# Other order of setup, turns, picks, first scores and early maxima in an attention and expert FFN kernel

### What does this kernel compute?

```python
def attn(x):                          # x + attention, then x + MLP
    q, k, v = split(ln(x, ln1_g, ln1_b) @ w_in.T + b_in)
    scores = q @ k.T / sqrt(16)
    allowed = (idx % 8 == 0)[:, None] | (idx[:, None] == idx[None, :])
    x = x + softmax(where(allowed, scores, -inf)) @ v @ w_out.T + b_out
    return x + gelu(ln(x, ln2_g, ln2_b) @ w1.T + b1) @ w2.T + b2
def ffn(x):                           # one of 8 experts for each row
    top1 = argmax(x @ gate_W.T + gate_b)
    base = x @ wi_W.T + wi_b
    return relu(base + x @ lora_A[top1].T @ lora_B[top1].T) @ wo_W.T + wo_b
x = layernorm(x + attn(x))
x = layernorm(x + ffn(x))
```

### What was edited?

- Setup: the weight groups are taken in another order; on VectorE the K, V and Q weights come before the constant row, and each first use waits for its own weights instead of all for six. The bias sums of the MLP (8 products) are two steps of four beside chunks 5 and 6, no longer one piece before group 10. Groups 10 to 13 stand within the first two items; one raw weight tile lies in another place.
- Turns: in the projection and the tail the second turn of an M block stands between the halves of "dn"; in the attention the turns, gate and "pi" are at other items, and "pi" of an F block in the tail is in its own first item.
- Picks: the 12 vector steps are four parts of three, instead of two of six. The normalisation of an F block is two parts of two tiles.
- First scores: step 0 of each batch's attention is in the last item of the projection, and one maximum with it.
- Maxima ahead of the attention come in twos, at fixed items, on two pairs of banks in turn; 12 for each batch (before: 12 for the first, 16 for the others), and one beside the first scores.

```diff
-EARLY = 2 * MPP
 LEAD = MPP + MPP // 2
+EARLY = LEAD
...
-    def after(k, f):
+    def after(k, f, at):
 
         if k < 0:
             return
+        what = BLOCKS[k][0]
         if f == 2:
             put(("la", k))
-        elif f == 4:
+        if what == "M" and f == at:
             put(("lb", k))
-        elif f == 5:
+        if what == "F" and f in (3, 4):
+            put(("lf", k, f - 3))
+        if f == (at + 1 if what == "M" else 5):
             put(("st", k))
...
-            now = {0: (6, 7), 1: (8, 9), 2: (10,), 3: (11,), 4: (12,), 5: (13,)}
+            now = {0: (5, 6, 7), 1: (8, 9)}
             for j in range(9):
                 piece(*todo.pop(0))
                 for g in now.get(j, ()):
                     put(("wt", g))
-                for s in {5: [("l2a", k)], 6: [("l2b", k)], 7: [("tn", k, 0)], 8: [("tn", k, 1), ("pa", b, CHUNKS[4])]}.get(j, []):
+                for s in {5: [("l2a", k), ("bi", 0)], 6: [("l2b", k), ("bi", 1), ("tn", k, 0)], 7: [("tn", k, 1)],
+                          8: [("pa", b, CHUNKS[4])]}.get(j, []):
                     put(s)
-            for j in range(MEND, GROUPS):
-                extra[j - MEND] = [("wt", j)]
+            weights = {0: (10, 11), 1: (12, 13)}
+            for g in range(MEND, GROUPS):
+                weights[2 + g - MEND] = (g,)
             share = [3, 2, 3, 2, 3, 2]
-            early = LEAD
+            twos = (10, 12, 14, 16, 17, 19)
...
+            twos = (16, 17, 24, 25, 32, 33)
...
+            for g in weights.get(j, ()):
+                put(("wt", g))
+            if usual == "F" and f == 7:
+                put(("pi", ready))
             down(0)
+            if usual == "M" and f == 7:
+                put(("tn", ready, 1))
+            if j == n - 1:
+                put(("sc", b, 0, 0))
+                mx(b)
             down(1)
             put(("ev", i))
             if b and j == 7:
-                put(("tn", k + 1, 0))
+                put(("tn", ready, 0))
             if now:
                 piece(*now.pop(0))
             if b and j == 7:
-                put(("tn", k + 1, 1))
+                put(("tn", ready, 1))
             while now:
                 piece(*now.pop(0))
-            after(k - 1, f)
-            rows_in(k, f, 7)
             for s in extra.get(j, []):
                 put(s)
+            if usual == "M":
+                for s in {0 if j >= FT else 2: [("l2l", ready)], 3: [("l2a", ready)], 4: [("l2b", ready)],
+                          6: [("tn", ready, 0)]}.get(f, []):
+                    put(s)
+            elif usual == "F":
+                for s in {2: [("tn", ready, 0)], 3: [("tn", ready, 1), ("xw", ready)], 4: [("ga", ready)],
+                          5: [("pick", ready, 0), ("pick", ready, 1)], 6: [("pick", ready, 2), ("pick", ready, 3)]}.get(f, []):
+                    put(s)
+            after(k - 1, f, 5)
+            rows_in(k, f, 7)
             if ended is None and not todo:
                 ended = j
             if ended is not None:
                 if j == ended + 1:
                     put(("stx", b, CHUNKS[-1]))
-                if j in (ended + 2, ended + 4, ended + 6):
-                    put(("kld", b, (j - ended) // 2 - 1))
-                d = j - ended - 5
-                if d >= 0 and (mine[0] < early) and (d % 3 != 2 or n - j <= early - mine[0]):
+                if j in (ended + 2, ended + 4, ended + 10):
+                    put(("kld", b, (ended + 2, ended + 4, ended + 10).index(j)))
+                if j in twos:
+                    mx(b)
                     mx(b)
                 if j == n - 4:
                     put(("mt", b, 0))
                     put(("mtd", b, 0))
-            if not (b and j < FT):
-                if BLOCKS[ready][0] == "M":
-                    for s in {0 if j >= FT else 2: [("l2l", ready)], 3: [("l2a", ready)], 5: [("l2b", ready)], 6: [("tn", ready, 0)],
-                              7: [("tn", ready, 1)]}.get(f, []):
-                        put(s)
-                else:
-                    for s in {3: [("tn", ready, 0)], 4: [("tn", ready, 1), ("xw", ready)], 5: [("ga", ready)],
-                              6: [("pick", ready, 0), ("pick", ready, 1)], 7: [("pi", ready)]}.get(f, []):
-                        put(s)
-        assert mine[0] == early, mine
+        assert mine[0] == EARLY + 1, mine
...
-            if p and kk == (1 if len(blocks) == 2 else 3):
+            if p and kk == 1:
...
-        s, hook = 0, []
-
-        ahead = 2 if len(blocks) == 2 else 0
+        s, hook = 1, []
+
+        places = [(0, 2, 4, 7)] * 2 if len(blocks) == 2 else [(0, 2, 3, 7), (0, 1, 3, 7), (1, 2, 4, 7)]
         for quarter in range(4 * n):
+
+            ahead = min(2, quarter // 2) if len(blocks) == 2 else 0
             while s < STEPS_B and s * 4 * n <= (quarter + ahead) * STEPS_B:
                 step(s)
                 s += 1
             i, part = FT * blocks[0] + quarter // 4, quarter % 4
             k, f = i // FT, i % FT
             ready = k + 1
+            at = places[k - blocks[0]]
             if part == 0:
                 put(("up", i, 0))
             elif part == 1:
                 put(("up", i, 1))
                 pending.append(i)
-                after(k - 1, f)
+                after(k - 1, f, 4)
                 rows_in(k, f, 6)
+                if f == at[2] + 1:
+                    put(("pick", ready, 1))
+                if f == at[2] + 2:
+                    put(("pick", ready, 3))
             elif part == 2:
                 down(0)
-                hook = {0: [("tn", ready, 0)], 2: [("tn", ready, 1), ("xw", ready)], 4: [("ga", ready)], 7: [("pi", ready)]}.get(f, [])
+                hook = dict(zip(at, ([("tn", ready, 0)], [("tn", ready, 1), ("xw", ready)], [("ga", ready)], [("pi", ready)]))).get(f, [])
+                taken = bool(hook)
+                if hook and hook[0][0] == "pi" and alone and alone[0][0][0] == "mt":
+                    turned_out(s, False)
                 for one in hook:
                     put(one)
                 if not hook:
-                    turned_out(s, hook)
+                    taken = turned_out(s, False)
             else:
                 put(("ev", i))
-                turned_out(s, hook)
+                turned_out(s, taken)
                 down(1)
-                if f == 4:
+                if f == at[2]:
                     put(("pick", ready, 0))
-                if f == 5:
-                    put(("pick", ready, 1))
+                if f == at[2] + 1:
+                    put(("pick", ready, 2))
...
+                if f == 0 and BLOCKS[k][0] == "F" and k != first:
+
+                    down(0)
+                    put(("pi", k))
+                    put(("up", i, 1))
+                    down(1)
+                else:
+                    put(("up", i, 1))
+                    down(0)
+                    if k == first and f == 7:
+                        put(("tn", k + 1, 1))
+                    down(1)
                 put(("ev", i))
-                after(ended, f)
                 for s in extra.get(f, []):
                     put(s)
+                after(ended, f, 4)
 
         chain = out_chain(b)
         items(first, {0: [("l2l", middle)] + chain[0], 1: chain[1], 2: chain[2], 3: chain[3], 4: [("l2a", middle)],
-                      5: [("ld", middle), ("l2b", middle)], 6: [("tn", middle, 0)], 7: [("tn", middle, 1)]}, first - 1)
+                      5: [("ld", middle), ("l2b", middle)], 6: [("tn", middle, 0)]}, first - 1)
         items(middle, {0: [("ld", third)], 3: [("tn", third, 0)], 4: [("tn", third, 1), ("xw", third)], 5: [("ga", third)],
-                       6: [("pick", third, 0), ("pick", third, 1)], 7: [("pi", third)]}, first)
-        items(third, {2: [("la", middle)], 4: [("lb", middle)], 5: [("tn", last, 0)], 6: [("tn", last, 1), ("xw", last), ("ga", last)],
-                      7: [("pick", last, 0), ("pick", last, 1), ("pi", last)]}, -1)
+                       6: [("pick", third, 0), ("pick", third, 1)], 7: [("pick", third, 2), ("pick", third, 3)]}, first)
+        items(third, {1: [("la", middle)], 3: [("lb", middle)], 4: [("tn", last, 0)], 5: [("tn", last, 1), ("xw", last)],
+                      6: [("ga", last), ("pick", last, 0), ("pick", last, 1)], 7: [("pick", last, 2), ("pick", last, 3)]}, -1)
...
+        _at = 0 if _s[2] * MPP + _s[3] < EARLY and _s[3] % 2 else MX
+        _banks = [_at, _at + 1]
...
+                elif what == "lf":
                     k = LN[("la", a[0])]
                     pool.wait_ge(rstd_done, k + 1)
                     y = rows[ROW_OF[a[0]]]
-                    for i in range(CT):
+                    for i in range(AT * a[1], AT * a[1] + AT):
...
+                for k in (0, 1, 3, 4, 2):
+                    group(k)
...
+                elif part == 1:
...
-                    return
```

(114 more changed lines are left out.)

28 lines of the change are left out of this document (12 added, 16 removed).

### What did one profiled run look like?

How to read it: one execution, slowest core, us unless ns; L and a number is a source line. 1 busy time by engine, 2 the same in 40 slices (tenths; PEclk the granted TensorE clock), 3 DMA queues, 4 the chain that set the end, 5 groups by cost and what they waited for, 6 DMA issues and landing times.

```text
span 1514.1 us, 26426 instructions
## 1 busy us (share of the span) xinstructions
PE 1426.0 (94%) x10167; PEld 1071.3 (71%) x10167; DVE 837.3 (55%) x1792; ACT 725.7 (48%) x1071; POOL 649.9 (43%) x533
## 2 busy tenths in 40 slices
PE   6889899999999999999999999999998999999888
PEld 5678555678878666568878765667887865557777
DVE  7756576646556465544646456552664637663242
ACT  3444455553434555554444455455354455555433
POOL 2654321338734413145764331324874432133555
PEclk9999899999999999999999999999999999999999
DMA  6573123215651223112682113210556112310100
GB/s 220 175 191 74 37 49 74 53 49 194 194 118 43 59 53 62 39 42 96 205 198 69 51 40 61 64 42 28 189 188 150 44 42 55 63 25 29 42 15 28
DMA packets 91393, 130.50 MB, mean 86 GB/s; under 512 B 8314, under 2 KB 68180, under 8 KB 88148
## 3 DMA queue, kind: packets, MB, share of 16 engines
q1 hardware_dynamic: 91268, 128.82, 31.2%
HBM read 68.08 MB, written 60.57 MB: 85 GB/s over the span
## 4 chain that ended last, share of the span: by engine, by line
PE 75%; DVE 10%; POOL 4%; SPq 3%; DMA 3%; issue 3%; ACT 2%; POOLq 0%; DVEq 0%; ACTq 0%
PE ps L1506 18%; PE ps L1507 15%; PE ps L1508 15%; PE ps L1686 9%; PE ps L1675 6%; PE ps L1660 5%; DVE mx L1384 2%; PE ps L1734 2%; PE ps L1756 2%; PE ps L1722 2%; POOL rows L992 1%; DMA k_d<-kst 1%; PE ps L1692 1%; DMA kslot<-ones_d 1%; SPq L796 1%
## 5 line engine op out<-in xcount | busy, mean ns | idle before, releaser
L1384 DVE TENSOR_REDUCE mx<-ps 128x2 f32<-128x1024 f32 x256 | 313.2, 1223 | 257.9 <-PE ps L1660 242.9
L1115 ACT ACTIVATE prob<-ps 128x1024 f32<-128x1024 f32 x256 | 261.8, 1023 | 155.0 <-PE ps L1675 154.7
L1007 POOL TENSOR_TENSOR hid0l<-gel,hid0h 128x512 fp32r<-128x512 f32 x86 | 112.5, 1308 | 230.2 <-ACT hid0h L1157 230.2
L1007 POOL TENSOR_TENSOR hid1l<-gel,hid1h 128x512 fp32r<-128x512 f32 x85 | 110.8, 1304 | 229.5 <-ACT hid1h L1157 229.4
L1007 POOL TENSOR_TENSOR hid2l<-gel,hid2h 128x512 fp32r<-128x512 f32 x85 | 111.2, 1308 | 220.6 <-ACT hid2h L1157 220.6
L1149 ACT ACTIVATE gel<-ps,cols 128x512 f32<-128x512 f32 x128 | 88.2, 689 | 186.3 <-PE ps L1508 177.8
L1686 PE MATMUL ps<-prob,vals 128*32 128x256 f32 x2048 | 165.4, 395 | 0.0
L1151 ACT ACTIVATE gel<-ps 128x512 f32<-128x512 f32 x128 | 76.5, 597 | 178.5 <-PE ps L1756 178.5
L1675 PE MATMUL ps<-qslot,kslot 50*128 50x256 f32 x1024 | 130.3, 333 | 6.6 <-ACT prob L1115 6.6
L1675 PEld LDWEIGHTS ps<-qslot,kslot 50*128 50x128 f32 x1024 | 77.2, 187 | 72.2 <-issue 47.4
L1660 PE MATMUL ps<-kslot,qslot 48*128 48x512 f32 x512 | 109.7, 425 | 9.4 <-DVE mx L1384 5.9
(11 more groups left out here) (244 smaller groups left out, 3930.1 us busy)
## 6 DMA issues: line engine op xcount, KB each, us to landing
k_d<-kst SPq DMA_DIRECT2D x192, 128.0 KB
kslot<-k_d SPq DMA_DIRECT2D x64, 384.0 KB
xin<-in_L_attn_x SPq DMA_DIRECT2D x32, 256.0 KB, 4.2
rows<-xs_d SPq DMA_DIRECT2D x16, 512.0 KB, 5.8
y_d<-rows SPq DMA_DIRECT2D x15, 512.0 KB, 3.1
rows<-y_d SPq DMA_DIRECT2D x15, 512.0 KB, 4.3
out<-rows SPq DMA_DIRECT2D x15, 512.0 KB, 4.4
xs_d<-xin SPq DMA_DIRECT2D x28, 256.0 KB, 2.7
```

What stands on the lines that cost most here:

```text
L1007: nc.gpsimd.tensor_tensor(hid[i % RING][1][:], gel[i % 2][:], hid[i % RING][0][:], ALU.subtract).then_inc(lo_done, 1)
L1115: nc.scalar.activation(prob[(n - 1) % 2][:].rearrange("p e i q -> p (e i q)"), ps[:, 0:2, :].rearrange("p a n -> p (a n)"), ACT.Exp).then_ ...
L1384: nc.vector.tensor_reduce(best[:, :, j % NQ], ps[:, MX:MX + 2, :], AX.X, ALU.max).then_inc(maxr_done, 1)
```

### How fast was the old version?

| | |
|---|---|
| median of 3 runs | 1518.51 us (1518.29 to 1728.65) |
| profiled execution: its own time | 1515.91 us |
| profiled execution: span | 1514.1 us, mean granted clock 0.987 |
| PE busy | 1426.0 us (94%) |
| DVE busy | 837.3 us (55%) |
| ACT busy | 725.7 us (48%) |
| POOL busy | 649.9 us (43%) |

### What did the forecast say?

The prediction took the tensor engine to bound the kernel and summed 7 + 5 + 4 + 3 + 3 + 1 = 23 us of gain, so 1518.5 - 23 = 1495.5 us; it predicted 1496 us, range 1480 to 1512 us.

### Did it help?

Change in run time: -4.4%.

The changed kernel takes 1452.57 us (median of 4 runs, 1452.28 to 1455.2) against 1518.4 us: 65.8 us less; the ratio over the fast runs is 0.9559 with a 95% interval of 0.9538 to 0.958. That is nearly three times the forecast gain of 23 us, and outside the range of 1480 to 1512 us. Of the four runs of the kernel before, the one of 1728.65 us was a slow one, and without it their median is 1518.29 us.

A forecast was written before the change was run, and what follows sets the result against it.

The forecast's parts named there:

- At most 88 us of gaps, and the clock, can be won: Whole kernel: TensorE busy 1426.0 of 1514.1 us, so only gaps of at most 88 us and lowered-clock cost can be won.
- The start gives about 7 us: Start, 20 to 60 us: split bias sums and four weight groups behind the first item give about 7 us with some clock.
- Picks in four parts and the turn put off: 5 us, and 4 us of clock: Turn of the picked part: 5 of 6.4 us of wait come back, and about 4 us of lowered clock behind the picks.
- First scores: 3 us: Attention starts: placing the first scores in the projection gives 3 us; scores waited 6.6 us for the exponential.
- Maxima: 3 of 5.9 us: Maxima on alternating banks give 3 of the 5.9 us that they waited for the reduction before.
- The tail's 4.6 us stay, as its output chain is not reordered: Tail: 4.6 of the 10.9 us that turned tiles waited for normalised rows stay, its output chain not being reordered.
- 1 us from the halves around the turns: Turned tiles waiting for normalised rows: the halves around the turns give 1 us more.
- The other side (1525 us), two reductions of 1.22 us in a row in the way of normalisations: Vector-heavy stretches: two maxima per item put two reductions before needed normalisations and splits; longer-waiting turns outweigh the gain, 1525 us.

### Why was the prediction wrong?

The direction was right and the size was not: 23 us forecast, 65.8 us measured. The main cause of the gain is the order of the small steps of VectorE and GpSimd (normalisations, picks, the copies out of the turned banks) and of TensorE's own turns and gate against them: with that order alone as before, the kernel took 1493.62 us, 41.0 us more than the changed one. Second come the row maxima that run ahead of the attention, now in pairs and fewer: with them as before it took 1469.28 us, 16.7 us more.

The step that failed is how the sum was made. It took the rows of named waits of TensorE, 5 to 11 us each, as the stock to win from, and gave each part of the change a share of one row. Three terms were far too small by it: 3 us for the maxima (16.7 measured), nothing for the tail's wait (8.1 us for the one move that removed it), and 1 us for the moved turns (4.2 us in the M blocks, and up to 12.3 us in the attentions of three blocks). Point by point:

- *At most 88 us of gaps, and the clock, can be won.* The total stayed under this bound, but not all of the gain came from what it counts. The idle time fell by 41.5 us, and TensorE's busy time by 22.0 us with the same 10167 matmuls, of which the clock is at most 9.5 us (an estimate from mean clock and span of both). Busy time holds more than the matmuls' own: a full matmul behind a group of small ones takes 0.50 us in place of 0.39.
- *The start gives about 7 us.* No gain shows in the time. With the old setup the kernel took 1452.37 against 1452.57 us. In the traces its first activation comes 4.1 us later, and two blocks on 1.1 us of that are left: 1.5 us go to weight groups that the changed kernel does two items later, and 3.4 us to a single item that waited for a load, 12.62 against 9.17 us. Kernels with the new setup have that item at 9.4 to 13.2 us, so what the setup is worth without it is open, up to 4.5 us (1.1 + 3.4).
- *Picks in four parts and the turn put off: 5 us, and 4 us of clock.* The wait fell from 6.4 to 0.2 us, but the new order is not what it took for the larger part. With picks, gate and turns in their old order only the tail's 2.5 us of it came back; at the first attention neither the 3.8 us nor the lowered clock did. The clock fell to 0.50 there again with the maxima and the first scores as before and the picks as changed, and the last block before that attention was 42.6 us long, against 31.7 in the changed kernel and 44.7 before. In that kernel TensorE didn't wait for the pick there either. So either part of the change alone removes the 3.8 us of wait, while most of the block's length and the 4 us of clock belong to maxima and first scores. The picks were not undone alone.
- *First scores: 3 us.* The size can't be told from the time: 2.1 us measured, with 1454.71 us when they are undone, within scatter. At the two attention starts where they act that trace is 7.1 us longer, after the attention has spent half of what the last projection block saves; other stages, which that edit doesn't touch, were 6 us shorter. The wait for the exponential fell by 4.8 us, and 2.0 us of it came back.
- *Maxima: 3 of 5.9 us.* 16.7 us measured. A maximum alone in an item makes it 0.63 us longer, the second of two 0.21 us. Before, a later projection had 16 lone ones, after it has six pairs. The 0.4 us that pairing saves each time, 10.1 us for 24 pairs, and most of the 0.63 us of each maximum that is no longer there are in no row of waits, only in the distance between items. The wait that this term was about, for a reduction, fell from 5.9 to 3.0 us; it is 4.8 us with the maxima as before and 6.2 us with only the order as before, so the order did more to it than the banks.
- *The tail's 4.6 us stay, as its output chain is not reordered.* They went, with 13.0 us in the tail in all. The chain is as before, but the reciprocal root that follows it stood behind a finished block's normalisation of 4.83 us on GpSimd, and that is now in two parts with the root between them. With this undone alone the kernel took 1460.63 us, 8.1 us more. The wait names VectorE, but VectorE itself was idle for 10.45 us, released by GpSimd's root, and the prediction didn't follow it there.
- *1 us from the halves around the turns.* The last item of the later projections' middle M blocks, 4.25 or 4.8 us before, takes 3.55 us, and 4.25 with the old order: 0.7 us each, six times. In the two attentions of three blocks the old order costs 6.9 and 5.4 us. In the first of them TensorE idled 5.6 us in place of 1.2, with no single wait above 1.4 us (the longest was the turn of the maxima, for the bank of the turn before it), and its clock fell to 0.97 in one block. The two attentions' 12.3 us are more than the largest row of waits, 10.9 us.
- *The other side (1525 us), two reductions of 1.22 us in a row in the way of normalisations.* It did not come. The two reductions ran in 2.36 us ahead of the next block's sums, and TensorE waited 0.8 us in all in the three blocks around them.

What stays open: how the 41.0 us split among picks, turns and attention places, beyond the 8.1 us of GpSimd's normalisations that were run alone; the stages give only where they fall. Also open is how much of the maxima's 16.7 us needs the second pair of banks.

### What carries over to other kernels?

When one engine is nearly always busy, don't bound a reordering by its named waits: measure the distance between equal landmarks (here one activation for each item) and compare items that differ in one step, as that shows the price of a lone small matmul and of every wait too short for a row. For a wait that does show, follow it back one engine further and ask what stands ahead of the needed step in that engine's order; work that nobody waits for, such as a finished block's normalisation, belongs behind it or in pieces. A term that is taken from one visible wait needs its own run: here the wait for the pick closed at the first attention without the new order of the picks. And a start that ends 4.1 us earlier can be worth nothing in the end, if an item behind it waits for a load.

### What did the runs show of the hardware?

- A copy or cast of 128x128 on VectorE took 0.23 us alone and up to 1.24 us beside a GpSimd step, a `tensor_scalar` tile of 128x256 0.40 us and up to 2.495 us. GpSimd off the critical path lengthened the very step that TensorE was waiting for.
- These small matmuls were cheaper in company: two of 48 rows between full ones cost an item 0.63 us, four cost 0.84 us. The Trainium skill, "TensorEngine Tiling (Array Packing)", section "Key Properties", says that changing the tiling mode drains TensorE. The longer first matmul behind each group (0.50 against 0.39 us) fits that, but no run here changed the row count alone.
- A wait of 3.85 us on TensorE at the first attention of the kernel before, and one of 4.71 us in the tail with the normalisations undone, were each followed by 5 us at a granted clock of 0.50, which is 1.2 GHz.
- One item of the very first block, its fifth, took between 9.1 and 13.2 us from kernel to kernel, also where the edit lay far behind it: 12.62 us in the changed kernel, 9.36 us with the first scores undone, with a wait for VectorE's split of 3.04 against 1.29 us. VectorE in turn stood idle until a 512 KB load had landed, in the changed kernel and then with the first scores undone:

```profile
82.25 1.41 DVE L1302 BATCH_NORM_STATS2 stats<-x1in 128x6 f32<-128x256 f32 x4 [4.34 <-DMA x1in<-x_d]
78.70 1.40 DVE L1299 BATCH_NORM_STATS2 stats<-x1in 128x6 f32<-128x256 f32 x4 [2.61 <-DMA x1in<-x_d]
```

From issue to landing that load took 6.9 us in the first and 5.2 us in the second; it took 6.4 to 6.9 us in the four kernels with the item above 12 us, and 5.2 to 5.7 us in the four with it under 10 us. This moves the whole time by up to 4 us, and makes differences of 2 us between such kernels uncertain. Why the load takes longer in some of them is open.
